# An attention stage whose chain from first residual to projection runs in halves of four sequences

## The diff under test

From tile 1 on, the chain from the reciprocal to the copy of the values is cut into two halves of four sequences, with its own semaphore counts. `pv_sb` gets two buffers, h1 is left with one. TensorE and ScalarE no longer finish a tile's 8 sequences before the next projection: step i now covers sequences 4 to 7 of tile i + 1 and 0 to 3 of tile i + 2, with the first half's transpose and projection placed between them; the product of a sequence trails its scores by one sequence across tiles too. The scales of h3 get two buffers, the second half's third residual of the last tile moves from GpSimd to VectorE, the preparation of the bias rows moves behind the first half's moments, and the routing of the last three tiles and the calls at the end are placed anew. The h2 scales keep their eleven small instructions per call, in another order. The core of the diff:

```diff
-        pv_sb = sb("pv_sb", [P, SEQS, D + 1], scope=early)
-        h1 = [sb("h1_even", [P, SEQS, D], scope=early)]
+        pv_sb = [sb(f"pv_sb{u}", [P, SEQS, D + 1], scope=early) for u in range(2)]
+        h1 = sb("h1", [P, SEQS, D], scope=early)
...
+            def half1(i, g):
+                return 2 * i + g, GROUP_L[g]
...
+            AHEAD, LATE = 5, 4
+
+            def steps(i):
+                turn = [(i + 1, l) for l in range(AHEAD if i == 0 else LATE, SEQS)]
+                turn += [(i + 2, l) for l in range(LATE)]
+                return [(j, l) for j, l in turn if j < POS]
...
-                    def first_residual(i):
-                        pool.wait_ge(rec_ready, done1(i))
-                        if i >= 2:
-                            pool.wait_ge(n2_ready, done1(i - 2))
-                            pool.wait_ge(h2_ready, done1(i - 2))
-                        h = h1[i % 2]
-                        pool.tensor_tensor(h[:], pv_sb[:, :, 0:D],
-                                           rec[:].unsqueeze(2).broadcast_to([P, SEQS, D]),
+                    def first_residual(i, g):
+                        k, ls = half1(i, g)
+                        pool.wait_ge(rec_ready, k + 1)
+                        pool.wait_ge(n2_ready, k - 1)
+                        pool.wait_ge(h2_ready, k - 1)
+                        h = h1[:, ls]
+                        pool.tensor_tensor(h, pv_sb[i % 2][:, ls, 0:D],
+                                           rec[:, ls].unsqueeze(2).broadcast_to([P, OWN, D]),
                                            ALU.mult).then_inc(pv_read, 1)
-                        pool.wait_ge(pv_read, done1(i))
-                        order_b.link(pool.tensor_tensor(h[:], h[:], n_aug[:, :, i, 0:D], ALU.mult))
-                        pool.tensor_tensor(h[:], h[:], h_all[:, i], ALU.add).then_inc(h1_ready, 1)
-
-                    def scales_h2(i):
-                        for k, ls in parts1(i):
-                            n = ls.stop - ls.start
-                            mean, var = moments1[:, ls, 0], moments1[:, ls, 1]
-                            pool.wait_ge(m1_ready, k + 1)
-                            if i >= 1:
-                                pool.wait_ge(n2_ready, done1(i - 1))
-                                pool.wait_ge(h2_ready, done1(i - 1))
...
+                        pool.wait_ge(pv_read, k + 1)
+                        order_b.link(pool.tensor_tensor(h, h, n_aug[:, ls, i, 0:D], ALU.mult))
+                        pool.tensor_tensor(h, h, h_all[:, i, ls], ALU.add).then_inc(h1_ready, 1)
+
+                    def scales_h2(i, g):
+                        k, ls = half1(i, g)
+                        mean, var = moments1[:, ls, 0], moments1[:, ls, 1]
+                        pool.wait_ge(m1_ready, k + 1)
+                        if i >= 1:
+                            pool.wait_ge(n2_ready, k - 1)
+                            pool.wait_ge(h2_ready, k - 1)
...
-                    scales_h2(0)
+                    for g in range(2):
+                        scales_h2(0, g)
                     for i in range(POS):
-                        for n in range(4):
+                        for n in range(2):
                             score_product(i, n)
                         if i == 0:
-                            first_residual(1)
+                            first_residual(1, 0)
+                        else:
+                            third_residual(i - 1)
+                            if i + 1 < POS:
+                                scales_h2(i + 1, 0)
+                        for n in range(2, 4):
+                            score_product(i, n)
+                        if i == 0:
+                            scales_h2(1, 0)
                         if i + 1 < POS:
-                            scales_h2(i + 1)
+                            first_residual(i + 1, 1)
+                        if i >= 1:
+                            scales_h3(i - 1, *parts3(i - 1)[0])
+                        if i + 1 < POS:
+                            scales_h2(i + 1, 1)
                         for n in range(4):
                             value_product(i, n)
-                        if i >= 1:
-                            scales_h3(i - 1, *parts3(i - 1)[0])
-                        if i == POS - 1:
-                            scales_h3(i, *parts3(i)[0])
                         if i + 2 < POS:
-                            first_residual(i + 2)
-                        third_residual(i)
-                    scales_h3(POS - 1, *parts3(POS - 1)[1])
+                            first_residual(i + 2, 0)
+                    for k, ls in parts3(POS - 1):
+                        scales_h3(POS - 1, k, ls)
...
                     def copy_pv(j, l):
-                        if j >= 1 and l % OWN == 0:
-                            act.wait_ge(pv_read, l // OWN + 1 if j == 1 else done1(j - 1))
+                        if j >= 2 and l % OWN == 0:
+                            act.wait_ge(pv_read, 2 * (j - 2) + l // OWN + 1)
                         act.wait_ge(pv_done, SEQS * j + l + 1)
-                        act.activation(pv_sb[:, l, :], pv_ps[:, 0:D + 1], ACT.Copy).then_inc(pv_copied, 1)
+                        act.activation(pv_sb[j % 2][:, l, :], pv_ps[:, 0:D + 1], ACT.Copy).then_inc(pv_copied, 1)
...
-                    n2_of(0, *parts1(0)[0])
-                    for l in range(SEQS):
-                        attend(1, l)
+                    n2_of(0, 0)
+                    for l in range(AHEAD):
+                        exp_scores(1, l)
+                        if l >= 1:
+                            copy_pv(1, l - 1)
                         if l == 0:
                             copy_t("q", 0, 0)
                         if l == 1:
                             keep_keys_values(0, 0)
-                            n2_of(0, *parts1(0)[1])
+                            n2_of(0, 1)
                         if l == 2:
                             copy_t("q", 0, 1)
                             keep_keys_values(0, 1)
-                        if l in (5, 6):
-                            h2_of(0, *parts1(0)[l - 5])
-                    copy_pv(1, SEQS - 1)
-                    HEAD_AT = {0: 3, 1: 6}
-                    for i in range(POS):
-                        if i + 2 < POS:
-                            for l in range(SEQS):
-                                attend(i + 2, l)
-                                if i >= 3 and l < 2:
-                                    expert_rows(i - 3, i - 3, GROUP_L[l], l == 1)
-                                if i >= 2 and l in (2, 3):
-                                    n3_of(i - 2, i - 2, GROUP_L[l - 2], l == 3)
-                                if i >= 2 and l in (4, 5):
-                                    copy_t("g", i - 2, l - 4)
-                                if HEAD_AT.get(i) == l:
-                                    head_exp(i)
-                            copy_pv(i + 2, SEQS - 1)
-                        else:
-                            expert_rows(i - 3, i - 3, ALL_L)
+                        if l in (3, 4):
+                            h2_of(0, l - 3)
+                    last = POS - 1
+                    for i in range(last):
+                        turn = steps(i)
+                        for j, l in turn:
+                            attend(j, l, i == 0 or (j, l) != turn[0])
+                            if i >= 1 and (j, l) == (i + 1, LATE):
+                                h2_of(i, 1)
+                            if i >= 3 and (j, l) in ((i + 1, LATE + 1), (i + 1, LATE + 2)):
+                                expert_rows(i - 3, i - 3, GROUP_L[l - LATE - 1], l == LATE + 2)
+                            if (j, l) == (i + 1, SEQS - 1):
+                                n2_of(i + 1, 0)
+                            if (j, l) == (i + 2, 0):
+                                copy_t("q", i + 1, 0)
+                            if i >= 2 and j == i + 2 and l in (0, 1):
+                                n3_of(i - 2, i - 2, GROUP_L[l], l == 1)
+                            if (j, l) == (i + 2, 1):
+                                h2_of(i + 1, 0)
+                                keep_keys_values(i + 1, 0)
+                                head_exp(i)
+                            if i >= 2 and j == i + 2 and l in (2, 3):
+                                copy_t("g", i - 2, l - 2)
+                        copy_pv(*turn[-1])
+                        if i == last - 1:
+                            copy_t("q", i + 1, 0)
                             n3_of(i - 2, i - 2, ALL_L)
+                            h2_of(i + 1, 0)
+                            keep_keys_values(i + 1, 0)
                             copy_t("g", i - 2, 0)
                             copy_t("g", i - 2, 1)
-                        if i not in HEAD_AT:
                             head_exp(i)
-                        if i + 1 < POS:
-                            n2_of(i + 1, *parts1(i + 1)[0])
```

(184 more changed lines are left out.)

122 lines of the change are left out of this document (59 added, 63 removed).

## What the kernel has to compute

```python
# layer 0: parameter-free self-attention within one sequence
n1 = layernorm(h)
m = einsum('bnd,bmd->bnm', n1, n1)
h = h + einsum('bnm,bmd->bnd', softmax(m), n1) * n1      # first residual, h1
h = h + ffn0(layernorm(h))
# layer 1: 8 heads of 16; at every position the 8 SEQUENCES attend to each other
q, k, v = split(layernorm(h) @ W.T + b)                  # per position, (seq, head, 16)
scores = q . k * 16 ** -0.5
attn = softmax(where(scores == 0, -inf, scores))
h = h + attn @ v                                         # third residual, h3
x = layernorm(h)
probs = softmax(x @ Wg + bg)                             # gate over 8 experts
pmax, route = max(probs), argmax(probs)
# afterwards: each token's row, times pmax, goes through its expert, ordered by expert
```

## The kernel as it stood

| what | value |
|---|---|
| time, median of 3 runs | 596.4 us (595.07 to 598.03) |
| the profiled execution's own time | 597.04 us |
| its span in the profile | 595.2 us |
| VectorE busy | 425.5 us (71%) |
| TensorE busy, matmuls | 434.3 us (73%) |
| GpSimd busy | 317.4 us (53%) |
| ScalarE busy | 313.4 us (53%) |
| mean granted TensorE clock | 0.845 of full speed |

### Its profile

How to read it: one execution, slowest core, us unless ns; L and a number is a source line. 1 busy time by engine, 2 the same in 40 slices (tenths; PEclk the granted TensorE clock), 3 DMA queues, 4 the chain that set the end, 5 groups by cost and what they waited for, 6 DMA issues and landing times. The chain is left out here.

```text
span 595.2 us, 10342 instructions
## 1 busy us (share of the span) xinstructions
PE 434.3 (73%) x3106; PEld 401.9 (68%) x3106; DVE 425.5 (71%) x889; ACT 313.4 (53%) x758; POOL 317.4 (53%) x284
## 2 busy tenths in 40 slices
PE   4979999889996897897897216301431289999995
PEld 4968999888995795885885214301421189999995
DVE  6688776552686698948988999997249955565654
ACT  3456666666654755755855626404420157666751
POOL 3655552033579749928958957745107777750000
PEclk9989999999997897897897658555555579999998
DMA  4001430000000100100200200200335056775553
GB/s 144 27 26 28 164 67 1 2 1 2 1 1 0 37 2 0 36 1 0 73 2 0 70 0 2 70 0 0 100 104 139 18 170 186 204 211 165 175 163 91
DMA packets 37315, 36.95 MB, mean 62 GB/s; under 512 B 7228, under 2 KB 26844, under 8 KB 37132
## 3 DMA queue, kind: packets, MB, share of 16 engines
q1 hardware_dynamic: 35612, 32.82, 18.6%
q0 software_dynamic: 1504, 3.08, 2.0%
q10 hardware_dynamic: 144, 0.38, 0.2%
HBM read 27.00 MB, written 9.27 MB: 61 GB/s over the span
## 5 line engine op out<-in xcount | busy, mean ns | idle before, releaser
L1142 PE MATMUL scores_ps<-nT_all 128*128 128x128 f32 x576 | 74.4, 280 | 8.3 <-ACT expo L578 8.3
L473 POOL TENSOR_TENSOR pool_products<-pool_probs,values 128x1024 f32<-128x1024 f32 x24 | 55.5, 2342 | 46.3 <-DVE pool_probs L959 46.3
L1151 PE MATMUL pv_ps<-n_aug,expo 128*128 128x129 f32 x576 | 75.8, 283 | 2.8 <-ACT pv_sb L587 2.8
L1142 PEld LDWEIGHTS scores_ps<-nT_all 128*128 128x128 f32 x576 | 70.6, 197 | 10.1 <-ACT expo L578 9.0
L1151 PEld LDWEIGHTS pv_ps<-n_aug,expo 128*128 128x128 f32 x576 | 71.0, 198 | 3.7 <-issue 3.1
L463 POOL TENSOR_TENSOR pool_products<-queries_keys 128x1024 f32<-128x1024 f32 x24 | 56.0, 2369 | 12.4 <-ACT values L644 12.4
L578 ACT ACTIVATE expo<-scores_ps,shift_col 128x384 f32<-128x384 f32 x96 | 53.5, 577 | 15.0 <-PE scores_ps L1142 11.7
L1469 PE MATMUL y_ps<-w_now,hidden_T 128*128 128x128 f32 x432 | 59.7, 281 | 1.9 <-DVE y_bias L1661 1.5
L1459 PE MATMUL hT_ps<-xT_sorted,w_now 128*128 x432 | 58.8, 281 | 0.0
L1424 POOL DMA_INDIRECT h_all<-expert_rows,source x47 | 47.8, 1017 | 17.4 <-issue 8.8
L1469 PEld LDWEIGHTS y_ps<-w_now,hidden_T 128*128 128x128 f32 x432 | 52.4, 191 | 5.5 <-issue 3.5
(11 more groups left out here) (231 smaller groups left out, 1066.4 us busy)
## 6 DMA issues: line engine op xcount, KB each, us to landing
w_now<-w SPq DMA_DIRECT2D x54, 256.0 KB
expert_rows<-h_all SPq DMA_DIRECT2D x6, 512.0 KB, 4.2
out<-y SPq DMA_DIRECT2D x46, 64.0 KB
x_in<-xT SPq DMA_DIRECT2D x7, 375.0 KB, 2.9
h_rows<-h SPq DMA_DIRECT2D x5, 512.0 KB, 3.3
w_sb<-w SPq DMA_DIRECT2D x1, 2048.0 KB, 7.8
h_all<-expert_rows,source POOLq DMA_INDIRECT x47
tokw_sb<-tok_w SPq DMA_DIRECT2D x3, 192.0 KB, 4.8
```

The lines of the kernel that those rows point to most:

```text
L473: pool.tensor_tensor(pooled[:, n, :].rearrange("p (h c m) -> p h c m", h=HEADS, m=SEQS), pool_probs[:, n].unsqueeze(2).broadcast_to([P, HE ...
L1142: last = pe.matmul(bank[:, m * P:(m + 1) * P], nT_all[:, l, at:at + P], nT_all[:, l, j * P:(j + 1) * P], start=True, stop=True)
L1151: last = pe.matmul(pv_ps[:, 0:D + 1], expo[l % 2][:, m, :], n_aug[:, l, m, :], start=(m == 0), stop=(m == POS - 1))
```

## Expected

The prediction took VectorE to bound the attention stage, waiting only on late ScalarE answers. It summed 596.4 - 19 (loop) - 4 (end) = 573.4 us and predicted 573.5 us, between 563 and 587 us.

## On the chip

Faster: a run takes 3.2% less time than it did.

The changed kernel takes 577.1 us (575.6 to 578.1, median of 4 runs) where the kernel before took 595.7 us beside it: a ratio of 0.968, 95% interval 0.9652 to 0.9707, 18.6 us less. The profiled execution took 578.1 us with a span of 576.4 us.

A forecast was written before the change was run, and what follows sets the result against it.

The forecast's parts named there:

- the loop term: Five tiles of the attention loop: halves bring back 19 of 29.4 us of VectorE waits, a tile in about 42 us.
- the end term: End of the attention stage: tile 4's route no longer holds VectorE up for 6.8 us; 4 us of it counted.
- The bound: Attention stage: VectorE sets the end, idles only because ScalarE answers late; its arithmetic stays about 40 us a tile.
- the 29.4 us of waits: VectorE, five tiles: waits for reciprocal copies, head exponential and values that come from doing eight sequences in one piece.
- The estimate of 9.7 us a tile for the halved scales: GpSimd: h2 scales run twice at half width, 9.7 instead of 6.1 us a tile; GpSimd near 39 us, fits.
- The way to a slower kernel: ScalarE stands at first half's n2, exponentials queue, TensorE stalls every tile: 48 us a tile, 608 us; chance of slower 0.07.

## Afterwards

### Why the prediction was right, and the step of it that was off

The change made the kernel faster by 18.6 us, to 577.1 us; the forecast was 573.5 us with a range of 563 to 587 us, made of 19 us in the loop over five tiles and 4 us at the end. The range and the direction held. The two terms measured 10.7 us and 8.5 us: one was nearly twice too large, the other half of what came. That the total is within 4 us of the forecast is in part luck, as the loop term was 8.3 us too large and the end term 4.5 us too small.

**The main cause.** The time fell by two separate gains: 10.7 us in the loop over five tiles, from the chain done in halves of four sequences with the buffers and call places that belong to it, and 8.5 us behind the loop, from the routing and the last calls placed anew.

**The bound.** The forecast took VectorE to set the pace, waiting only because ScalarE answers late, and its work to stay. The work stayed: 190.7 us before, 192.0 us after in the five tiles. The wait for the values between tiles (7.8 us) went away altogether, those for the copies fell from 11.1 to 8.3 us and those for the head exponential (the exponential of the scores between sequences) only from 10.5 to 10.1 us. So of the 29.4 us of waits that the forecast counted, 11.0 us came back. It left out this one, of the kernel before from 140 to 368 us, which went away too:

```profile
DVE max_logit L1020 <- ACT exp_logit L650: 3.9, 2, 2.0
```

Against that, 2.2 us of waits for the gate product and 1.3 us for GpSimd's products are new, and VectorE works 1.3 us more.

**The loop term, and why it came out at 10.7 us.** The forecast's step was that 19 of 29.4 us of waits would come back and a tile would take about 42 us; the mean was 43.6 us. It added up waits as if each were a cost of its own. In the changed kernel tiles 2 and 3 take 44.2 and 44.3 us for 39.5 us of work because a loop over four engines sets their pitch: VectorE's moments of the first half, GpSimd's scales from them, ScalarE's n2 (the normalized rows for the projection), TensorE's step behind it, and VectorE's routing, which waits for the gate product that ends this step. The timelines of the changed kernel in tile 3, which VectorE begins at 277.05 us, show it. ScalarE:

```profile
287.79 1.65 ACT L613 ACTIVATE n_work<-h,shift_n,scale_n 128x128 f32<-128x128 f32 x4 [8.27 <-POOL shift_n L447]
...
297.55 1.64 ACT L613 ACTIVATE h_all<-h,minus_mean_rstd_h,gain_h 128x128 f32<-128x128 f32 x4
...
300.48 0.70 ACT L639 ACTIVATE head_scores<-head_scores 128x512 f32<-128x512 f32 x1
```

TensorE, and then the wait on VectorE that closes the loop:

```profile
289.49 1.11 PE L1212 MATMUL t_ps<-ident,n_work 128*128 128x128 f32 x4 [7.60 <-ACT n_work L613]
290.40 2.77 PE L1189 MATMUL scores_ps<-nT_all 128*128 128x128 f32 x12
292.96 2.78 PE L1198 MATMUL pv_ps<-n_aug,expo 128*128 128x129 f32 x12
...
300.79 1.50 PE L1198 MATMUL pv_ps<-n_aug,expo 128*128 128x129 f32 x12
...
307.32 1.93 PE L1260 MATMUL gate_ps<-gatew_sb,n_work_T 128*128 128x8 f32 x16
```

```profile
309.36 0.23 DVE L1027 TENSOR_REDUCE max_logit<-gate_ps 128x8 f32<-128x64 f32 x1 [1.09 <-PE gate_ps L1260]
```

VectorE has the first half's moments 5.9 us into the tile, GpSimd needs 4.8 us for the scales, and only then does ScalarE begin n2, after 8.3 us of standing there, with TensorE idle 7.6 us behind it. From that point TensorE works without a pause of more than 0.1 us and ends its step with the gate product of the tile two behind, at 309.25 us. VectorE's routing waits for exactly that product, and from it to the next tile are 12.0 us. The legs are 5.9, 4.8, 21.6 and 12.0 us; as they follow each other in time their sum is the tile by itself, 44.3 us, and proves nothing. What shows the loop is what happened when calls in it were moved. With the head exponential taken ahead of the h2 and key calls its 10.1 us of waits vanished, but the gate product came 32.9 us into tile 3 instead of 32.3 us, the waits for it rose from 2.2 to 9.6 us, and the kernel took 578.5 us, no less. With the routing moved out of the loop, tiles 2 to 4 took 126.5 us together instead of 130.8 us and the kernel 575.0 us; with both moved 126.1 us and 571.7 us. That the kernel with both is faster than the one with the routing alone is not beyond doubt, as their intervals overlap.

Tile 0 has another limit in part. There ScalarE stood 5.4 us at n2 while VectorE waited 8.0 us for a copy queued behind it; with n2 placed behind that copy as well as the head exponential ahead, the tile became 2.4 us shorter, and the time stayed (578.2 us).

The Trainium skill, in "PSUM — Partial Sum Buffer", section "Engine vs sequencer instructions", calls the queues of ScalarE, VectorE and GpSimd strict FIFO. The trace agrees: the exponential of the head scores ran at 300.48 us, behind 2.9 us of h2 and key calls that nothing on VectorE was waiting for.

**What brought the 10.7 us.** The cut into halves, with what came with it. With halves and the self-attention run eight sequences ahead, as the old order had it, instead of four, the kernel took 576.5 us and the five tiles 217.6 us against 218.0 us, so the four-sequence lead is not a cause. With the calls of the end alone rearranged in the kernel before, the five tiles took 226.5 us instead of 228.7 us, so the end is not the source either. The gain lies in two tiles: tile 0 fell from 52.5 to 46.9 us and tile 2 from 50.0 to 44.2 us, tiles 1 and 3 hardly moved. What the second buffers and the new places of the calls would bring without the halves was not tested.

**The end term.** The forecast counted 4 of the 6.8 us that VectorE waited for the routing of tile 4. The stretch got shorter by 8.5 us. With these calls alone rearranged in the kernel before, it took 588.6 us, 7.5 us less than the 596.1 us beside it: with tiles 3 and 4 routed inside tile 5 that wait is gone, the last moments no longer stand behind it, and the next wait for the gate, 8.2 us before, is 1.0 us; the last one rose from 2.6 to 5.0 us. The forecast counted only the first of these three waits, which fell from 17.5 to 6.0 us together; a new wait of 2.5 us for the head exponential and 0.9 us more work on VectorE stand against that.

**GpSimd.** The estimate of 9.7 us a tile for the halved scales came to 9.4 us (two times 4.7 us). GpSimd's work rose from 33.2 to 36.6 us a tile, against the 39 us named; it fits.

**The way to a slower kernel.** The forecast feared ScalarE standing at n2 with TensorE stalled behind it. That happens: ScalarE stands there 34.9 us in all, where the kernel before shows 0.4 us, and TensorE's waits for n2 rose from 27.1 to 36.1 us over the five tiles. But a wait of 9.5 us for the gate's normalized rows went away, so that TensorE's waits for ScalarE's normalized rows stayed what they were (36.6 and 36.1 us). Only tile 4 became longer (40.7 to 42.3 us, with a wait of 1.6 us for the head exponential that it did not have before); every tile stayed below the 48 us feared, and the longest, tile 0 at 46.9 us, was 52.5 us before. The stand at n2 is a leg of the loop of 44 us. No run moved the moments or the scales ahead, so what it is worth is not shown.

### What to carry to other kernels

A wait in the list is worth its length only if nothing else closes the same loop a moment later. Before adding waits up, follow one tile round all the engines and see which wait closes the loop. The sum of the legs is the pitch by itself, so move one call and look whether the closing event comes earlier; if it does not, the wait that went away was slack. A routing or a reduction for an older tile, placed in the middle of the busiest engine's program, can be what closes it. The end of a pipelined stage is a separate account: reorder it by itself and measure it by itself.

### What the runs showed of the hardware

The pause costs TensorE more than its own length. In the windows view of the changed kernel around the 7.6 us of idling in tile 3 (columns: stretch, length, PE busy and instructions, granted clock, DMA share, GB/s):

```profile
274.00:282.00 8.00, 7.89 (x71) 1.00 0.00 1
...
289.40:292.90 3.50, 3.41 (x16) 0.50 0.00 0
293.00:295.50 2.50, 2.50 (x13) 0.50 0.02 7
...
299.00:301.00 2.00, 1.89 (x16) 1.00 0.00 0
```

The granted clock was 1.00 (the 2.4 GHz level) ahead of the pause and 0.50 (1.2 GHz) behind it: twelve score products took 2.77 us and twelve value products 2.78 us at half clock, 1.50 us each at full clock, an estimated 2.6 us more on the loop. The Trainium skill, in "TensorE: Matmul & The Clock Gate", Part 1, has these two levels and ties the lower one to idling; the rows agree.

The same pause need not end the same way twice. Up to tile 2 the kernel with the head exponential moved ahead and the kernel with the routing moved as well issue the same calls. In tile 1 TensorE waited 3.6 us at the same place in both, with the clock at 1.00 until then; the rows are its timeline, first of the one, then of the other:

```profile
213.82 0.94 PE L1189 MATMUL scores_ps<-nT_all 128*128 128x128 f32 x6 [3.64 <-ACT values L655]
214.59 1.50 PE L1198 MATMUL pv_ps<-n_aug,expo 128*128 128x129 f32 x12
```

```profile
213.48 1.02 PE L1192 MATMUL scores_ps<-nT_all 128*128 128x128 f32 x6 [3.63 <-ACT values L655]
214.29 2.79 PE L1201 MATMUL pv_ps<-n_aug,expo 128*128 128x129 f32 x12
```

Over the whole tile the granted clock was 1.00 in the one and 0.88 in the other, and the tile took 38.7 and 42.6 us, the second with 3.9 us of waiting for the values behind it. So a difference of a few us between single tiles of two traces is no effect of an edit unless the granted clocks agree. Whole executions vary with the clock too: the kernel with both calls moved took 567.8 us at a mean clock of 0.878 and 575.1 us at 0.865.
